# Fused two-layer kernel with mixture-of-experts: dense experts on three batches, sorted tiles for five

### Which function is being tuned?

```python
x = x + tanh(g_xattn[0]) * attention16(LN(x), ctx)     # 16 heads of 64, 120 keys
x = x + tanh(g_ffn[0])   * moe0(LN(x))                 # 8 experts, hidden 256, ReLU, top 2
x = x + tanh(g_xattn[1]) * attention1(LN(x), ctx)      # one head of 128
x = x + tanh(g_ffn[1])   * moe1(LN(x))                 # 8 experts, hidden 512, SiLU, top 2
# moe1(xf): a shared expert for every token, and the weighted two chosen ones
tg, ti = top_k(softmax(relu(xf @ Wr1 + br1) @ Wr2 + br2), 2); tg = softmax(tg / 2)
out = silu(xf @ Ws1 + bs1) @ Ws2 + bs2
for e in range(8):
    h = silu(xf @ We1[e] + be1[e]) @ We2[e] + be2[e]
    out = out + sum(tg * (ti == e), -1)[:, None] * h
```

### Which lines change?

Dense experts take batches 0 to 2 (384 columns; the shared expert keeps its two halves of 512). Batches 3 to 7 go through the sorted path, as 17 tiles. `rank` is done in two parts, the first for batch 3 alone, whose two scatters then go ahead of the others; scatters go round three semaphores. Rows of the next group of tiles are asked for ahead of the group's W1. W1 of tile 16 reuses the place of tile 0. `comb` stands behind the shared expert's sum, works by chosen expert, and waits for each gather apart. From step 16 of the first attention, odd steps get their row sums from ScalarE's exponentials. Two empty places come into the list ahead of the tiles.

```diff
-    TILES = 2 * HALF // 128 + E - 1
+    DENSE = 3
+    SB = B - DENSE
+    SROWS = SB * TOK
+    TILES = 2 * SROWS // 128 + E - 1
     TG = 4
     TGROUPS = -(-TILES // TG)
     SLOTS = TILES * 128
-    PAGES = HALF // 128
+    PAGES = SROWS // 128
     RING = 3
     CW = C + 2
-    FREE = 1 + 2 * HALF
+    FREE = 1 + 2 * SROWS
+    W1_SLOTS = 16
+    LANES = 3
...
+    def batches_of(n, p, e):
+
+        if n == 3 and e < E:
+            return range(DENSE)
+        return range(HB * p, HB * (p + 1))
+
     def parts_of(unit):
-        return [("part", *unit, i) for i in range(HB)]
+        return [("part", *unit, i) for i in range(len(batches_of(*unit)))]
...
+    SUMMED = 16
...
-    scatters = [("scatter", i) for i in range(HB)]
-    rest = [[("stats", 2, 1)], sum(rest, []), [("xhat", 2, 1)], [("xT", 2, 1)], [("q1", 1)],
-            [("s1", 1), ("s1exp", 1)], [("top", 3, 0), ("tau", 0)], [("hot", 3, 0)], [("pT1", 1)],
+    scatters = [("scatter", i) for i in range(1, SB)]
+    rest = [[("stats", 2, 1)], sum(rest, []), [("xhat", 2, 1)], [], [("xT", 2, 1)], [("q1", 1)],
+            [("s1", 1), ("s1exp", 1)], [("top", 3, 0), ("tau", 0)], [("hot", 3, 0)],
+            [("pT1", 1), ("rank", 0), ("scatter", 0)],
             [("weights", 3, 0), ("o1", 1), ("stats", 3, 1)],
-            [("wT", 3, 0)], [("xhat", 3, 1)], [("xT", 3, 1), ("b2", 3, 0)], [("r1", 1)],
+            [("wT", 3, 0)], [("xhat", 3, 1)], [], [("xT", 3, 1), ("b2", 3, 0)], [("r1", 1)],
             [("logits", 3, 1), ("lexp", 3, 1), ("xbias", 3, 1)], [("top", 3, 1), ("hot", 3, 1)], [],
-            [("rank",), *scatters],
+            [("rank", 1), *scatters],
...
-    schedule.insert(summed, ("comb",))
+    schedule.insert(summed + 1, ("comb",))
...
+                    if j >= W1_SLOTS:
+                        wait_full(sp, ("upt", j - W1_SLOTS))
...
+            def wait_scattered(n):
+
+                for lane in range(LANES):
+                    sp.wait_ge(scattered[lane], 16 * len(range(lane, n, LANES)))
+
+            wait_scattered(2 * (SB - 1))
             load_w1(range(0, TG))
-            for k in range(2):
-                sp.wait_ge(scattered[k], 16 * HB)
+            wait_scattered(2 * SB)
             pages = xs_hbm.rearrange("(j s) c -> j s c", s=128)
-            for g in range(TGROUPS):
+
+            def load_rows(g):
+
                 for j in group_tiles(g):
                     page = sp.snap(page_regs[j], min_val=0, max_val=E * PAGES)
                     sp.dma_start(x_rows_wide[:, j, :], pages[bass.ds(page, 1), :, :].rearrange("a s c -> (a s) c")) \
                         .then_inc(xs_landed[j], 16)
+
+            load_rows(0)
+            for g in range(TGROUPS):
+                if g + 1 < TGROUPS:
+                    load_rows(g + 1)
                 load_w1(range(TG * (g + 1), min(TG * (g + 2), TILES)))
 
             sp.wait_ge(returned, 16 * TILES)
             for k in range(2):
-                at = HALF * k + 1
-                sp.dma_start(y_of[:, k], ys_hbm[at:at + HALF, :].rearrange("(i p) c -> p i c", p=128)) \
-                    .then_inc(gathered, 16)
-
-            for i, b in enumerate([*range(HB, B), *range(0, HB, 2)]):
-                sp.wait_ge(x_ready, i + 1 if b >= HB else HB + b + 1)
+                at = SROWS * k + 1
+                sp.dma_start(y_of[:, k], ys_hbm[at:at + SROWS, :].rearrange("(i p) c -> p i c", p=128)) \
+                    .then_inc(gathered[k], 16)
+
+            for b in [*range(DENSE, B), *range(0, DENSE, 2)]:
+                sp.wait_ge(x_ready, final_of[b])
...
+                    pool.wait_ge(slots_ready, 1 if i < HB - DENSE else 2)
                     if i == 0:
-                        pool.wait_ge(slots_ready, 1)
                         pool.wait_ge(loaded["xs_clear"], 16)
                     for k in range(2):
-                        if i:
-                            pool.wait_ge(scattered[k], 16 * i)
+                        lane, before = (2 * i + k) % LANES, (2 * i + k) // LANES
+                        if before:
+                            pool.wait_ge(scattered[lane], 16 * before)
                         pool.indirect_dma_start(
                             out=xs_hbm, out_offset=bass.IndirectOffsetOnAxis(
                                 ap=slots[:, k, i:i + 1].bitcast(U32), axis=0),
-                            in_=xhat_wide[:, HB + i, :], in_offset=None).then_inc(scattered[k], 16)
+                            in_=xhat_wide[:, DENSE + i, :], in_offset=None).then_inc(scattered[lane], 16)
...
+                        if i - 2 >= SUMMED:
+                            act.wait_ge(recip_ready, i - 1)
                         for h in range(HG):
+                            sums = {"accum_out": sum0[:, 1, h:h + 1]} if i >= SUMMED else {}
                             last = nc.scalar.activation(p0[i % 4][:, h, :], ps(("s0", i))[:, SK * h:SK * (h + 1)],
-                                                        ACT.Exp, bias=negmax[:, 1, h:h + 1])
+                                                        ACT.Exp, bias=negmax[:, 1, h:h + 1], **sums)
...
+                    width = TOK * len(batches_of(n, p, e))
+                    nc.scalar.activation(hT[:, u % 2, c, 0:width], ps(item)[:, 0:width], ACT.Relu if n == 1 else ACT.Silu,
...
-                    link(nc.vector.tensor_reduce(sum0[:, j % 2, :], p0[j % 4], AX, ALU.add))
+                    if j % 2 == 0 or j < SUMMED:
+                        link(nc.vector.tensor_reduce(sum0[:, j % 2, :], p0[j % 4], AX, ALU.add))
...
-                    dve.wait_ge(gathered, 16 * 2)
-                    for i in range(HB):
-                        b = HB + i
-                        for k in range(2):
+                    for k in range(2):
+                        dve.wait_ge(gathered[k], 16)
+                        for i in range(SB):
+                            b = DENSE + i
                             last = nc.vector.scalar_tensor_tensor(out=x[:, b, :], in0=y_of[:, k, i, :],
                                                                   scalar=comb_w[:, i, k:k + 1], in1=x[:, b, :],
                                                                   op0=ALU.mult, op1=ALU.add)
-                            if k == 0:
-                                link(last)
-                    link(last)
+                            if k == 1:
+                                last.then_inc(x_ready, 1)
+                        if k == 0:
+                            link(last)
...
-                    for i, b in enumerate(range(HB * p, HB * (p + 1))):
+                    for i, b in enumerate(batches_of(n, p, e)):
...
-                    last = product(dst[:, :], parts["w1" if n == 1 else "we1"][1:], xn_parts, slice(at, at + 128),
-                                   slice(HALF * p, HALF * (p + 1)))
+                    width = TOK * len(batches_of(n, p, e))
+                    last = product(dst[:, 0:width], parts["w1" if n == 1 else "we1"][1:], xn_parts,
+                                   slice(at, at + 128), slice(HALF * p, HALF * p + width))
...
+                    early = HB - DENSE
+                    first_b, end_b = (0, early) if item[1] == 0 else (early, SB + 1)
+                    n_ones = end_b - 1
+                    pe.wait_ge(sel_ready, item[1] + 1)
+                    last = nc.tensor.matmul(dst[:, 0:E * (end_b - first_b)], before_m[:],
+                                            sel[:, first_b:end_b].rearrange("p b e -> p (b e)"),
+                                            start=True, stop=(n_ones == 0))
+                    for i in range(n_ones):
+                        g = max(i + 1, first_b)
+                        last = nc.tensor.matmul(dst[:, E * (g - first_b):E * (end_b - first_b)], ones_m[:],
+                                                sel[:, i, :].unsqueeze(1).broadcast_to([128, end_b - g, E]),
+                                                start=False, stop=(i == n_ones - 1))
```

More of the change, by code:

```diff
@@ L147, in flamingo_kernel @@
         schedule += [("k0", c, p) for p in range(2)]
-        schedule += {2: [("xT", 0, 0)], 4: [("xT", 0, 1)], 7: [("xbias", 0)]}.get(c, [])
+        schedule += {3: [("xT", 0, 0)], 4: [("xT", 0, 1)], 7: [("xbias", 0)]}.get(c, [])
     schedule += [("q0", c, 0) for c in range(CH)]
@@ L238, in flamingo_kernel @@
         if item[0] in FILLS and 0 <= step < STEPS + LY - 1:
-            spare = (4, 6) if item[0] == "q0" else (0, 1) if item[0] == "up" else (6,)
-            plan(item, spare[turn % len(spare)])
+            spare = (0, 1) if item[0] == "up" else (6,)
+            plan(item, (4 + item[1] % 2 * 2) if item[0] == "q0" else spare[turn % len(spare)])
             turn += 1
@@ L309, in flamingo_kernel @@
         xnT = sb("xnT", [C, N])
-        w_q = sb("w_q", [C, INNER])
-        w_kv = sb("w_kv", [C, 2 * INNER])
-        w_out = sb("w_out", [128, CH, C])
+        w_wide = sb("w_wide", [128, 3 * INNER + CH * C])
+        w_q = w_wide[:, 0:INNER]
```

(80 more changed lines are left out.)

1 line of the change is left out of this document (removed).

### What does the profiler show before the change?

How to read it: one execution, slowest core, us unless ns; L and a number is a source line. 1 busy time by engine, 2 the same in 40 slices (tenths; PEclk the granted TensorE clock), 3 DMA queues, 4 the chain that set the end, 5 groups by cost and what they waited for, 6 DMA issues and landing times.

```text
span 293.7 us, 6258 instructions
## 1 busy us (share of the span) xinstructions
PE 276.9 (94%) x2157; PEld 238.3 (81%) x2157; DVE 185.5 (63%) x601; ACT 163.4 (56%) x354; POOL 96.4 (33%) x144
## 2 busy tenths in 40 slices
PE   3998997899989999999999999999999999999996
PEld 2576875688877887897988898889779899999985
DVE  2577968488899998347758577637867532432106
ACT  2595349878867668333553444767346321666470
POOL 1067206458856444010661122100102700155520
PEclk9999999999999999999999999999999999999999
DMA  5793400089800000180000000000000169701132
GB/s 137 222 278 89 18 0 3 0 254 245 158 3 2 1 2 0 32 295 2 0 2 0 0 3 1 2 0 0 2 0 12 53 192 264 242 27 40 38 98 71
DMA packets 20574, 20.49 MB, mean 70 GB/s; under 512 B 2017, under 2 KB 14969, under 8 KB 20544
## 3 DMA queue, kind: packets, MB, share of 16 engines
q1 hardware_dynamic: 19136, 18.09, 22.1%
q0 software_dynamic: 1120, 1.88, 2.9%
q10 hardware_dynamic: 288, 0.13, 0.2%
HBM read 15.86 MB, written 4.24 MB: 68 GB/s over the span
## 4 chain that ended last, share of the span: by engine, by line
PE 71%; DVE 16%; POOL 4%; issue 4%; ACT 2%; DMA 1%; DVEq 0%; POOLq 0%
PE bank L1274 12%; PE bank L1454 10%; PE bank L1247 7%; PE bank L1249 7%; PE bank L1248 7%; PE bank L1442 5%; PE bank L1435 5%; PE bank L1232 3%; DVE sum_sb L867 3%; PE bank L1192 3%; POOL p_sb L661 2%; DVE xhat_sb L930 2%; PE bank L1203 2%; DVE negmax_sb L856 2%; DVE stats_sb L917 2%
## 5 line engine op out<-in xcount | busy, mean ns | idle before, releaser
L808 ACT ACTIVATE hT_sb<-bank,cols_sb 128x512 f32<-128x512 f32 x72 | 48.7, 689 | 57.8 <-PE bank L1249 57.4
L661 POOL TENSOR_TENSOR p_sb<-p_sb,recip_sb 128x480 f32<-128x480 f32 x32 | 31.7, 989 | 41.7 <-DVE recip_sb L870 41.6
L1169 DVE SCALAR_TENSOR_TENSOR x_sb<-bank,wts_sb,x_sb 128x128 f32<-128x128 f32 x96 | 27.1, 343 | 24.8 <-PE bank L1454 17.0
L1274 PEld LDWEIGHTS bank<-we_sb,hT_sb 128*128 128x128 f32 x320 | 37.3, 192 | 1.3 <-issue 0.5
L1274 PE MATMUL bank<-we_sb,hT_sb 128*128 128x128 f32 x320 | 38.0, 276 | 0.0
L713 POOL TENSOR_TENSOR rstd_sb<-veps_sb,minus_half_sb 128x4 f32<-128x4 f32 (+1 forms) x11 | 11.0, 999 | 64.6 <-DVE veps_sb L922 64.1
L1454 PE MATMUL bank<-w_sb,hT_sb 128*128 128x128 f32 x256 | 31.5, 276 | 0.0
L1454 PEld LDWEIGHTS bank<-w_sb,hT_sb 128*128 128x128 f32 x256 | 30.4, 192 | 1.2 <-issue 0.4
L818 ACT ACTIVATE p_sb<-bank,bias_t_sb 128x128 f32<-128x128 f32 x60 | 17.1, 370 | 16.3 <-PE bank L1435 16.3
L704 POOL DMA_INDIRECT ys_hbm<-w_kv_sb,targets_sb x15 | 14.4, 960 | 31.0 <-DVE w_kv_sb L839 30.7
L1203 PE MATMUL bank<-ident_sb,p_sb 128*120 128x128 f32 x128 | 19.7, 279 | 3.1 <-POOL p_sb L661 2.8
(11 more groups left out here) (215 smaller groups left out, 594.2 us busy)
## 6 DMA issues: line engine op xcount, KB each, us to landing
xs_hbm<-col_rows_sb SPq DMA_DIRECT2D x1, 2145.0 KB, 16.0
we_sb<-in_L_ffn_We SPq DMA_DIRECT2D x1, 2048.0 KB, 8.4
w_sb<-in_L_ffn_We SPq DMA_DIRECT2D x8, 256.0 KB, 3.3
w_after_sb<-in_L_ffn_We SPq DMA_DIRECT2D x7, 256.0 KB, 4.1
w_sb<-in_L_ffn_w SPq DMA_DIRECT2D x1, 1024.0 KB, 10.5
w_kv_sb<-xs_hbm SPq DMA_DIRECT2D x15, 65.0 KB, 3.2
w_kv_sb<-in_L_xattn_w_kv SPq DMA_DIRECT2D x2, 256.0 KB, 5.1
x_sb<-in_x SPq DMA_DIRECT2D x1, 512.0 KB, 8.5
```

The costliest lines, as they stand in the source:

```text
L661: nc.gpsimd.tensor_tensor(p0[j % 4], p0[j % 4], recip0[:, j % 2, :].unsqueeze(2) .broadcast_to([128, HG, SK]), ALU.mult).then_inc(probs_re ...
L808: nc.scalar.activation(hT[:, u % 2, c, :], ps(item)[:, :], ACT.Relu if n == 1 else ACT.Silu, bias=cols[:, col:col + 1]).then_inc(read(item ...
L1169: last = nc.vector.scalar_tensor_tensor(out=x[:, b, :], in0=ps(key)[:, C * i:C * (i + 1)], scalar=w, in1=x[:, b, :], op0=ALU.mult, op1=ALU ...
L1274: last = nc.tensor.matmul(ps(key)[:, C * i:C * (i + 1)], hT[:, unit_at[(n, p, e)] % 2, c, 128 * i:128 * (i + 1)], we2[:, e, c, :], start=( ...
```

### What were the times without the change?

| what | value |
|---|---|
| time, median of 3 | 295.38 us (295.34 to 295.56) |
| profiled execution, own time | 295.41 us |
| its span | 293.7 us |
| TensorE (PE) busy | 276.9 us, 94% |
| VectorE (DVE) busy | 185.5 us, 63% |
| ScalarE (ACT) busy | 163.4 us, 56% |
| GpSimd (POOL) busy | 96.4 us, 33% |
| chain that ended last: PE, DVE | 71%, 16% |
| page read (xs_hbm to tile), issue to landing, median | 3.2 us |
| first attention's row sums on DVE (L867) | 32 of 0.642 us, 9.2% of the chain in 72 to 142 us |
| PE idle ahead of a named wait, 190 to 294 us | 0.6 us, once |

### What did the forecast say?

TensorE was taken as the limit in the last expert layer. The last tile some 3 us earlier, less 0.5 us at the end, plus 1.5 us from row sums gave about 4 us: 291.2 us, range 287.0 to 294.3 us.

### Faster or slower?

Change in run time: -1.4%.

| | before | after |
|---|---|---|
| time, median of 6 each | 295.41 us (295.34 to 295.65) | 291.54 us (290.21 to 292.39) |
| ratio to before, 95% interval | | 0.9859 [0.9833, 0.9885] |
| profiled execution, own time / span | 295.41 / 293.7 us | 290.38 / 288.3 us |
| PE busy / DVE busy | 276.9 / 185.5 us | 269.2 / 180.6 us |
| ACT busy / POOL busy | 163.4 / 96.4 us | 163.1 / 100.2 us |

The change gains 3.87 us, or 1.4%. Why they part is a question that the experiments come to last.

What follows compares the result with a forecast made beforehand.

Steps and rivals of the forecast that it cites:

- Row sums worth about 1.5 us, nothing else ahead of the last layer.: First attention: row sums given to ScalarE free VectorE, worth about 1.5 us there.
- The last layer's chain of waits is TensorE's products without a gap.: Last expert layer: TensorE is the limit, the chain of waits being its matmuls without a gap.
- TensorE's own work falls by 8.9 us in the last layer.: Last expert layer: eight dense experts save 12.7 us, two more tiles cost 3.8 us, so TensorE's work falls 8.9 us.
- Not all of it arrives, because rows come late; TensorE waits nearly 4 us ahead of the tiles, the last tile ends some 3 us earlier.: Ahead of the tiles: transposes possible at about 238 us, rows at about 241.8 us; last tile some 3 us earlier.
- the 287.5 us forecast for no wait at all: Whole kernel, if no wait for rows appeared ahead of the tiles: 287.5 us.
- Three semaphores do not shorten the scatters.: Behind the second rank: the eight scatters still go one after the other on GpSimd, not shortened by three semaphores.
- The end grows by 0.5 us, on VectorE.: End: shared sum ahead of ten additions of returned rows; VectorE ends this some 0.5 us later against the last tile.

Runs made afterwards that it cites:

- the last layer's part: The changed kernel with the three edits ahead of the last expert layer undone, against the kernel before: 293.90 us, ratio 0.9962.

### Why was the prediction right, and where its terms were off?

The forecast was 291.2 us with a range of 287.0 to 294.3 us; 291.54 us were measured. The direction came out, and the total did so partly by luck: ahead of the last layer 1.5 us were forecast and 2.44 us came, in the last layer 2.5 us were forecast (3 us at the last tile, less 0.5 us at the end) and 1.41 us came in the median. The two misses made up for each other.

- **"Row sums worth about 1.5 us, nothing else ahead of the last layer."** This step is mis-sized. The edits ahead of the last layer alone took the kernel from 295.31 to 292.87 us, 2.44 us, or 63% of the whole gain; this is the main cause of the measured outcome. By the trace of that kernel the row sums are worth about 1.2 us of it, as forecast within 0.3 us: VectorE was busy 35.35 of 38 us where they lay. The other 1.2 us stand where two small edits act that the sum left out: the first transposes of x one place later (a wait of 1.24 us disappears) and fixed banks for the query products. The three edits were not run apart.
- **"The last layer's chain of waits is TensorE's products without a gap."** It had one exception, and the sum missed it. In the kernel before, the chain ran on VectorE from 205.95 to 211.5 us, ahead of the transposes for routing the second half, and TensorE waited 0.6 us there. This is where the changed kernel waits 1.1 us.
- **"TensorE's own work falls by 8.9 us in the last layer."** Right as far as rows show it. A first product of a dense expert takes 0.17 us instead of 0.24 us, the second products 2.68 us instead of 3.57 us, and from the first tile's product to the last TensorE needs 3.9 us more (3.8 us forecast).
- **"Not all of it arrives, because rows come late; TensorE waits nearly 4 us ahead of the tiles, the last tile ends some 3 us earlier."** The amount was about right, 4.1 us of waits, 0.6 us of them there before; the place was not. TensorE lost only 1.4 us to the rows; 2.7 us went in three waits for VectorE earlier on, ahead of the routing transposes (1.1 us, before 0.6 us), the second rank (1.1 us) and the expert weights (0.5 us). Against the start of the layer, which came 2.80 us earlier, the rows were there about when forecast (238.7 us; 241.8 less 2.8 us forecast), and TensorE reached the transposes 2 us later than forecast (237.2 us; 238 less 2.8 us). With the rows read from zeros, without waiting for the scatters, the kernel took 290.27 us, 1.27 us less, and not the 287.5 us forecast for no wait at all. VectorE's part of routing, from the logits to the choice that the second rank needs, took 4.5 us before and 4.1 us after: narrower expert products hide less of a chain that hardly became shorter. Against the start of the layer the last tile ended 3.4 us earlier in a shorter execution (6.23 less 2.80 us), but only 1.6 us in a longer one.
- **"Three semaphores do not shorten the scatters."** Nearly: they came every 1.27 us instead of every 1.32 us, 0.3 us over eight.
- **"The end grows by 0.5 us, on VectorE."** The size was near, the place was not. From the last tile's last product the end grew by 0.83 us, but VectorE's last sum ended 0.1 us sooner behind that product than before (13.28 instead of 13.39 us). What grew is the part past VectorE's last sum, from 2.13 to 3.07 us. SyncE issues seven stores one behind the other there, 0.46 us each, instead of six, and five of them must wait for the returned rows. With two of them issued by ScalarE that part was 2.22 us; the time of that kernel, 291.17 us, does not show it apart from the spread.
- **What the forecast did not have: the clock.** In eight of twelve executions the changed kernel took 291.3 to 292.4 us, in four 290.2 to 290.9 us. In the trace of a longer one the granted clock falls from 1.00 to 0.50 for some 3 us, about 2 us after the wait for VectorE ahead of the routing transposes has ended, and the rank comes 1.58 us later than in a shorter one, whose clock stays at 1.00. With 1.1 us of products moved into that wait, one swap in the list, the kernel took 289.41 us, its five executions 0.9 us apart, with no fall in the one that was traced. So the swap brought 2.1 us, more than the 1.4 us that the last layer's part brings alone: about 1.0 us against a shorter execution, and the rest because the longer kind no longer came.

Not tried apart: the three semaphores, the order of page reads and W1, and the place of the shared sum.

### What carries over to other kernels?

Where an engine at 94% is given less work, look at the chains on other engines that this work hid: they need not shrink with it, and a place where they were just covered can become a wait. Look through the list for work whose inputs are long ready and put it into these waits: one swap gave 2.1 us here, more than the whole new split of the experts. And run the small edits of a large change alone: here they made 63% of its gain.

### What did the runs show of the hardware?

TensorE's granted clock fell to 0.50 some 2 us after a wait of 1.1 us, in one execution and not in another of the same program: the two traces show the same wait, up to 208.64 and 208.59 us, and only one the fall. The Trainium skill, "TensorE: Matmul & The Clock Gate", section "Part 1: The HAM clock gate", gives the clock gate two states, 1.2 and 2.4 GHz. The traces agree: 0.50 and 1.00, with other values only in windows across a change.

In one of the traces TensorE stopped for 1.1 us in the middle of a group of products, at 82 us, without any releaser in the profile; what held it there stays open.
